# Token loads of the gate-input stage three passes early, into four places, with the passes unrolled

### What is the reference?

```python
t = t + _L1_attn_ref(_ln_t(t), ...)
t = t + _L1_ffn_ref(_ln_t(t), ...)

def _L1_ffn_ref(x, U_i, V_i, b_i, U_f, V_f, b_f, U_c, V_c, b_c, U_o, V_o, b_o):
    xt = jnp.swapaxes(x, 0, 1)
    xi = xt @ U_i + b_i
    xg = xt @ U_c + b_c
    xo = xt @ U_o + b_o
    ...
    # a scan over the steps uses xi, xg, xo
```

### What does the change do?

Token loads go into four places instead of two, each with its own semaphore. Three loads are issued ahead of the first pass; in pass i the queue's program issues the load of tile i+3, once tile i-1 is normalised, and only then the store of tile i-4. VectorE's two readers of the token tile index it by i modulo 4. The loop is gone: on every engine all 36 passes are written out. The arithmetic and the other tiles stay.

```diff
-        tin = ph.sb("tin", [P, 2, U, D])
+        tin = ph.sb("tin", [P, 4, U, D])
...
-        t_in = [ph.sem(f"t_in{s}") for s in range(2)]
+        t_in = [ph.sem(f"t_in{s}") for s in range(4)]
...
         def iterations(eng, body):
 
-            for i in range(4):
-                body(i, i % 2, i // 2, lambda k, i=i: i - 2 * k >= 0)
-            with eng.Fori(2, NT // 2) as r:
-                for s in range(2):
-                    body(r * 2 + s, s, r, lambda k: True)
-            for i in range(NT, NT + 4):
-                body(i, i % 2, i // 2, lambda k, i=i: i - 2 * k < NT)
+            for i in range(NT + 4):
+                body(i, i % 2, i // 2, lambda k, i=i: 0 <= i - 2 * k < NT)
...
+                def load(i):
+                    sp.wait_ge(normed, HEAD + i - 3)
+                    sp.dma_start(tin[:, i % 4], tile_rows(t2_d, i)).then_inc(t_in[i % 4], 16)
+
                 def body(i, s, r, live):
-                    if live(0):
-                        sp.wait_ge(normed, HEAD + i - 1)
-                        sp.dma_start(tin[:, s], tile_rows(t2_d, i)).then_inc(t_in[s], 16)
+                    if i + 3 < NT:
+                        load(i + 3)
                     if live(2):
                         n = i - 4
                         sp.wait_ge(biased, HEAD + (n + 1) * U)
                         sp.dma_start(tile_rows(xg_d, n), xg[:, s]).then_inc(g_out[s], 16)
+                for i in range(3):
+                    load(i)
                 iterations(sp, body)
...
-                        dve.wait_ge(t_in[s], r * 16 + 16)
+                        dve.wait_ge(t_in[i % 4], i // 4 * 16 + 16)
                         for u in range(U):
-                            ins = nc.vector.bn_stats(stats[:, s, u, :], tin[:, s, u])
+                            ins = nc.vector.bn_stats(stats[:, s, u, :], tin[:, i % 4, u])
...
-                            ins = nc.vector.tensor_scalar(xl[:, s, u, :], tin[:, s, u, :], mv[:, s, u, 0:1], rstd[:, s, u, :], ALU.subtract, ALU.mult)
+                            ins = nc.vector.tensor_scalar(xl[:, s, u, :], tin[:, i % 4, u, :], mv[:, s, u, 0:1], rstd[:, s, u, :], ALU.subtract, ALU.mult)
```

### What does the profiler show before the change?

The page is one execution under the profiler, slowest core; times in us unless marked ns, Lnnn a source line. Parts: engine busy times, 40 slices in busy tenths (PEclk is TensorE's granted clock), DMA queues, the critical chain, the costliest instruction groups (busy, mean ns, idle before and its releaser), DMA issues. The chain is left out here.

```text
span 4138.3 us, 80479 instructions
## 1 busy us (share of the span) xinstructions
PE 3626.7 (88%) x29887; PEld 2981.7 (72%) x29887; DVE 2923.9 (71%) x4176; ACT 2330.6 (56%) x5708; POOL 1374.5 (33%) x730
## 2 busy tenths in 40 slices
PE   8873888688869997999999979999999787788897
PEld 5541666466648886888888878888888644688886
DVE  2657999799966774577777755777777644577787
ACT  2422777577754554566656655566666401477776
POOL 0355999799964552100000011000000000122254
PEclk9986999899989998999999999999999899999999
DMA  4355111411122333000000021000000133554565
GB/s 124 93 152 148 43 42 42 110 44 41 42 56 87 107 103 106 21 16 16 16 16 26 11 71 41 16 16 16 16 16 11 40 132 132 164 137 135 146 201 174
DMA packets 210637, 303.42 MB, mean 73 GB/s; under 512 B 18624, under 2 KB 156736, under 8 KB 209728
## 3 DMA queue, kind: packets, MB, share of 16 engines
q1 hardware_dynamic: 201152, 291.51, 23.6%
q10 hardware_dynamic: 9216, 8.39, 0.6%
HBM read 199.18 MB, written 100.66 MB: 72 GB/s over the span
## 5 line engine op out<-in xcount | busy, mean ns | idle before, releaser
L631 POOL TENSOR_TENSOR mp_Z<-mp_lvs,mx_rv 128x1280 f32<-128x1280 f32 (+1 forms) x256 | 796.1, 3615 | 63.1 <-ACT mp_lvs L554 38.5
L611 DVE TENSOR_TENSOR mp_Z<-mp_psL,mx_rv 128x2816 f32<-128x2816 f32 (+1 forms) x256 | 783.9, 3139 | 46.6 <-DMA mx_rv<-rv 25.1
L561 ACT ACTIVATE mp_cut<-mp_psO,mx_mask 128x128 f32<-128x128 f32 x2048 | 551.7, 406 | 155.1 <-PE mp_psO L504 155.1
L504 PE MATMUL mp_psO<-mp_Z,mp_pair 128*16 128x256 f32 x8192 | 502.7, 387 | 107.3 <-POOL mp_Z L631 94.9
L1198 PE MATMUL sv_psO<-at_v_hi,sv_p_hi 128*128 128x258 f32 x2048 | 583.2, 285 | 13.3 <-DVE sv_p_lo L1286 10.1
L1198 PE MATMUL sv_psO<-at_v_lo,sv_p_hi 128*128 128x258 f32 x2048 | 578.1, 282 | 0.0
L1198 PE MATMUL sv_psO<-at_v_hi,sv_p_lo 128*128 128x258 f32 x2048 | 577.6, 282 | 0.0
L504 PEld LDWEIGHTS mp_psO<-mp_Z,mp_pair 128*16 128x16 f32 x8192 | 338.5, 124 | 247.6 <-DVE mp_Z L611 136.0
L1217 ACT COPY sv_S<-sv_psS 128x512 f32<-128x512 f32 x512 | 300.8, 588 | 379.8 <-PE sv_psS L1172 265.7
L1261 DVE TENSOR_TENSOR sv_run<-sv_run,sv_S 128x512 f32<-128x512 f32 x448 | 314.5, 702 | 249.7 <-ACT sv_S L1217 249.1
L1286 DVE TENSOR_TENSOR sv_p_lo<-sv_S,sv_p_hi 128x512 fp32r<-128x512 f32 x512 | 354.0, 691 | 107.3 <-ACT sv_p_hi L1226 105.4
(11 more groups left out here) (221 smaller groups left out, 7080.0 us busy)
## 6 DMA issues: line engine op xcount, KB each, us to landing
re_xg<-xg SPq DMA_DIRECT2D x192, 384.0 KB, 3.3
xg<-ga_xg SPq DMA_DIRECT2D x32, 768.0 KB, 3.7
mp_pair<-att SPq DMA_DIRECT2D x128, 128.0 KB, 2.6
fr_xr<-in_x SPq DMA_DIRECT2D x16, 512.0 KB, 4.4
fr_xl<-in_x SPq DMA_DIRECT2D x32, 256.0 KB, 4.2
rv<-fr_rvs SPq DMA_DIRECT2D x16, 512.0 KB, 3.0
att<-mx_rv SPq DMA_DIRECT2D x16, 512.0 KB, 7.0
att<-fr_E SPq DMA_DIRECT2D x16, 512.0 KB, 6.6
```

The lines of the kernel that those rows point to most:

```text
L504: mm = pe.matmul(psO[32 * j:32 * j + 2 * H, c % 2, q, :], pair[:, s, :, :, c * YC + y], Z[:, c, y, :], start=True, stop=True, tile_positio ...
L561: ins = nc.scalar.activation(cut[:, s, c, :, h * DK:(h + 1) * DK], psO[:, c % 2, :, h * DK:(h + 1) * DK], ACT.Copy, scale=mask[:, h:h + 1])
L611: nc.vector.tensor_tensor(Z[:, c, 0:m], psL[:, s, 0:D].unsqueeze(1).broadcast_to([P, m, D]), rv[:, c * YC:c * YC + m, :], ALU.mult).then_i ...
L631: nc.gpsimd.tensor_tensor(Z[:, c, m:YC], lvs[:, s, :].unsqueeze(1).broadcast_to([P, YC - m, D]), rv[:, c * YC + m:(c + 1) * YC, :], ALU.mu ...
```

### How long did it take before?

| what | value |
|---|---|
| time, three runs | 4137.0, 4132.11, 4137.24 us |
| the profiled execution's own time | 4140.06 us |
| its span | 4138.3 us |
| mean granted clock of TensorE | 0.964 of full speed |
| first load of the gate stage issued | 3294.5 us |
| last store of the gate stage issued | 3546.4 us |

### What did the forecast say?

Loads set the gates stage's pace; once they leave the ring, TensorE does at 5.9 us a pass. 45 us from the stage plus perhaps 1 us at its head: 46 us off, 4091; predicted 4092 us, range 4083 to 4107.

### Did it help?

New time over old: 0.9868, so faster.

The changed kernel takes 4080.36 us, the median of four runs (4077.78 to 4089.23), against 4137.12 us before: the ratio is 0.9868 with a 95% interval of 0.985 to 0.9886, about 57 us less. That is 1.3% less, clear of the noise, and more than the forecast range of 4083 to 4107 us allowed.

What follows compares the result with a forecast made beforehand.

Steps and rivals of the forecast that it cites:

- The cause: Gates stage: each token load, queued behind a store awaiting this pass's bias additions, idles VectorE 111.0 us in 30 waits.
- The new bound: Gates stage after the change: TensorE runs nearly without gaps, 5.9 us a pass.
- 31.5 x 5.9 = 186: Gates stage, first to last bias addition: 31.5 passes at TensorE's 5.9 us give 186 us, 45 us less.
- The 7.32 us of the prediction: Gates stage before the change: 230.7 us from first to last addition for 31.5 passes, 7.32 us each.
- 3.4 us a pass: Gates stage: VectorE's own work, from 93.33 of 200 us busy, about 3.4 us a pass.
- The head: Start of the gates stage: the early loads gain perhaps 1 us.
- The stores: Gates stage queue: stores are not delayed, since the load ahead waits for tile i-1, normalised before the additions.
- The rival that was named: Unrolled gates stage: TensorE waits 3.63 us for code each pass, 131 us over 36, time about 4222; chance of slower 0.02.

### Why was the prediction right in its mechanism and short in its size?

**The cause, as forecast.** In the gate-input stage before, the queue's program issued the load of the next tile behind a store that waited for the bias additions of the same pass, so VectorE stood idle for tokens 111.0 us of the stage, and TensorE idled behind VectorE. The load was part of a ring: additions, store, load, statistics, next additions. With only the order of load and store exchanged (two places, loop kept) the kernel took 4079.38 us and the stage, from the first to the last bias addition, 175.3 us; with the whole change 4080.36 us and 175.2 us; before, 4137.12 us and 230.7 us. With three passes of lead into four places and the load left behind the store it was 175.2 us too (one run, 4077.75 us). The main cause of the gain, 55.5 of 230.7 us in the stage, is that the load left that ring; either half of the change, the order or the lead, does it.

The Trainium skill, page "DMA: Bandwidth & Descriptors", section "Rules for kernel authors", says to issue a DMA early and wait for its semaphore late so that its fixed setup cost overlaps with compute. The trace agrees: the load lands in 3.6 us after the change and in 3.7 us before it, and only the time of its issue made 111.0 us of waiting into 10.0.

**The new bound, as forecast.** The prediction said that TensorE would run nearly without gaps once the load was out of the way. It is busy 170.00 of 170 us in the stage's middle, and 0.65 to 0.75 us more work for VectorE in every pass left the 175.2 us as they were.

**The step that failed: the term "31.5 x 5.9 = 186".** This was the forecast of the stage after, 31.5 passes from the first to the last bias addition. The pass that TensorE needs was taken as 5.86 us, from the first matmul of a pass to the end of its transposes, and rounded up. The pass measures 5.59 us from one pass's first matmul to the next's. The term came out 186 - 175.2 = 11 us too long, so that the stage gained 55.5 us and not 45, and the forecast of 4092 us was about as much too high against 4080. Three things are in it:

- An end that overlaps: the transposes of the pass after the change are drawn from 3317.16 for 0.60 us, to 3317.76, but the next matmul starts at 3317.59. The 0.17 us at the end of a pass are not TensorE's alone. The 5.86 us also held a start after idle: from the first matmul to the transposes it was 5.26 us there, and 5.16 us in gapless running. Together 0.27 us, in 29.5 passes 8.0 us. The Trainium skill, page "Perfetto Trace Analysis", section "Tensor Engine Instruction (MATMUL, LD_WEIGHTS)", says that the end of a TensorE instruction is an estimate worked out from its size and not observed; the overlap of 0.17 us agrees with that.
- The last two passes have no transposes and take 5.16 us: 2 x 0.7 = 1.4 us.
- Rounding 5.86 to 5.9: 31.5 x 0.04 = 1.3 us.

The right number stood in the trace of the kernel before, in the last passes of the stage, which no longer load anything and so already ran at TensorE's pace. There the additions of the second block follow each other by 5.60 us with transposes and by 5.16 us without (timeline of the kernel before):

```profile
3529.54 0.96 DVE L1436 TENSOR_TENSOR ga_xg<-ga_psG,ga_bias 128x768 f32<-128x768 f32 x1 [1.55 <-PE ga_psG L1399]
...
3535.14 0.96 DVE L1436 TENSOR_TENSOR ga_xg<-ga_psG,ga_bias 128x768 f32<-128x768 f32 x1 [1.55 <-PE ga_psG L1399]
...
3540.30 0.96 DVE L1436 TENSOR_TENSOR ga_xg<-ga_psG,ga_bias 128x768 f32<-128x768 f32 x1 [1.55 <-PE ga_psG L1399]
```

29.5 x 5.60 + 2 x 5.16 = 175.5 us would have been the term.

**What the gap had cost besides idling.** In the middle of the stage before, 26 passes took 199.02 us from first matmul to first matmul (3325.08 to 3524.10), 7.65 us each and 2.06 us more than the 5.59 after. The 7.32 us of the prediction are the mean of the whole stage, and passes without a gap at its two ends are in it; VectorE's work, put at 3.4 us a pass by that mean, is 3.6 us by this one. Most of the 2.06 us is TensorE's idle time: it was busy 158.68 of 200 us there, so 1.58 us idle and 6.07 us busy a pass. Of the 0.48 us of busy time above 5.59, 0.27 us are the drawn end and the start after idle from above; the other 0.2 us come from three passes at a lower clock, whose matmuls took 7.12 us instead of 5.43. The first and the last of these starts, and between them a slow pass and the one behind it, in the kernel before:

```profile
3325.08 5.21 PE L1399 MATMUL ga_psG<-ga_w,ga_xT 128*128 128x512 f32 x15 [1.74 <-DVE ga_xg L1436]
...
3409.26 7.12 PE L1399 MATMUL ga_psG<-ga_w,ga_xT 128*128 128x512 f32 x16 [1.87 <-DVE ga_xg L1436]
...
3416.85 5.43 PE L1399 MATMUL ga_psG<-ga_w,ga_xT 128*128 128x512 f32 x16
...
3524.10 5.40 PE L1399 MATMUL ga_psG<-ga_w,ga_xT 128*128 128x512 f32 x16 [1.89 <-DVE ga_xg L1436]
```

The slow pass in two stretches of time, behind one of the pass before it (us, then busy time and count of each engine, granted clock, DMA share, GB/s):

```profile
3401.60:3407.40 5.80, 5.79 (x20) 3.38 (x20) 1.86 (x5) 0.00 (x0) 0.00 (x0) 1.00 0.53 181
3409.30:3413.90 4.60, 4.60 (x9) 2.62 (x10) 1.58 (x4) 0.00 (x0) 0.00 (x0) 0.63 0.59 198
3413.90:3415.50 1.60, 1.60 (x5) 0.72 (x4) 0.73 (x2) 0.00 (x0) 0.00 (x0) 1.00 0.24 85
```

TensorE idled 1.87 us up to 3409.26, and over the next 4.6 us the granted clock is 0.63 of full speed, a mixture of its two levels (1.2 and 2.4 GHz) that is mostly the lower; then it is 1.00. The lower clock cost no time here: the three passes took 7.58 to 7.60 us up to the next pass's first matmul, the other 23 took 7.56 to 7.81, because the slow matmuls ran into the time in which TensorE would have idled, and no gap followed them. Of the 24 gaps in these passes (1.70 to 1.94 us) three were followed by the lower clock, those of 1.87, 1.88 and 1.94 us, and two of 1.89 us were not; what decides it these runs do not show. With the passes unrolled and the loads as before, gaps of the same kind (1.67 to 2.15 us) brought it back once. Over the 170 us without gaps after the change the clock is 1.00. The Trainium skill, page "TensorE: Matmul & The Clock Gate", section "HAM oscillation", describes a kernel in which a wait for DMA, longer than the gaps here, brings the lower clock back after every burst of matmuls; the trace agrees for three gaps of 24.

**The smaller terms.** The head was to gain 1 us; it lost 0.6: from the stage's first DMA issue to the first addition it took 24.3 us instead of 23.7. VectorE's first wait is 10.0 us instead of 8.4, and the slowest token load lands in 7.3 us instead of 5.2; that the three early loads beside the weights are the reason is not shown, since with the same early loads and the load put back behind the store the head took 23.6 us, with a first wait of 9.6 us. The stores were not delayed, as said: the last addition is followed by the next stage's first DMA issue after 5.9 us before and 6.0 us after. Stage by stage, from the stage's first DMA issue to the next stage's: 260.3 us before, 205.5 us after, 54.8 us less; in the two profiled executions the span fell by 59.6 us, because the stages ahead of it, which are not touched, ended 6.1 us earlier in the second and the last stage took 1.3 us longer. Those 6.1 us are not of the change: with the passes unrolled and nothing else the stage began at 3286.0 us, 5.1 us earlier than in the profile before, in a kernel that is no faster.

**The rival that was named.** That TensorE might wait for fresh code in every pass of the unrolled program was priced at up to 131 us. Unrolling alone took 4133.03 us beside 4135.11 us for the kernel before (95% interval of the ratio 0.9989 to 1.0008), and the passes without gaps are as long unrolled as in the loop: 175.2 us a stage with the whole change, 175.3 us with only the order exchanged. The Trainium skill, page "Runtime: NRT & Kernel Launch", section "Instruction fetch mechanics", says that straight code is fetched ahead while a taken branch can break that, and gives it as a reason to unroll. The first half agrees with these runs; a gain in time from unrolling a loop of 14 rounds they do not show.

### What carries over to other kernels?

Two places for a tile hide nothing when the load is issued, in the queue's program, behind a store that waits for the work of the same pass: follow the ring from the wait through the queue to the load, and move the load ahead of the store (or further ahead in passes) before adding places or unrolling. The pace that remains is read from the spacing of equal instructions in passes where the bottleneck engine has no gap, such as the last passes of a pipeline after its loads have ended, not from one pass's start to its drawn end. A slower clock costs time only where it lengthens the pass: here three slow passes were no longer than their neighbours, because they used up the gap that would have followed.

### What was not expected of the hardware?

Gaps of 1.87 to 1.94 us between bursts of about 5.9 us were three times followed by the lower clock (0.63 over 4.6 us behind one of them), though TensorE was busy 79% of the stage's middle, while two gaps of 1.89 us were not. The lower clock cost no time, since the pass was set elsewhere.

The distance of a load from the store of 768 KB that the same queue issued before it shows in its landing: issued 0.40 us after the store (four places, load behind the store) it took a median of 4.2 us, issued 0.84 us after it (the changed kernel) 3.6 us. The kernel before shows the same: 4.2 us with its passes unrolled, where the load follows the store by 0.4 us, and 3.7 us in its loop, where it follows by 0.7 to 0.9 us. With passes of lead it costs nothing: the stage took 175.2 us either way.
